# Order of masks, small steps and scores in the attention stage of a conv, attention and expert kernel

**Profile.** How to read it: one execution, slowest core, us unless ns; L and a number is a source line. 1 busy time by engine, 2 the same in 40 slices (tenths; PEclk the granted TensorE clock), 3 DMA queues, 4 the chain that set the end, 5 groups by cost and what they waited for, 6 DMA issues and landing times.

```text
span 476.7 us, 9083 instructions
## 1 busy us (share of the span) xinstructions
PE 437.0 (92%) x2982; PEld 303.7 (64%) x2982; DVE 348.0 (73%) x1090; ACT 282.1 (59%) x677; POOL 174.8 (37%) x304
## 2 busy tenths in 40 slices
PE   6998999999878988979999999999998888898996
PEld 4786777766467887969898954344444544445553
DVE  5288989867777657886988864637667879887673
ACT  3478766533557877747788876765674243343441
POOL 4400002203134563382884333415351354443441
PEclk9999999999989998979999999999999989999899
DMA  7300000000400000012120004112112122132141
GB/s 178 149 2 2 1 1 0 1 2 0 89 3 1 1 2 1 2 36 55 41 49 2 2 3 152 56 40 69 44 44 87 52 65 72 45 112 79 54 137 25
DMA packets 13567, 20.94 MB, mean 44 GB/s; under 512 B 4592, under 2 KB 6384, under 8 KB 13008
## 3 DMA queue, kind: packets, MB, share of 16 engines
q1 hardware_dynamic: 12896, 19.92, 14.8%
q10 hardware_dynamic: 624, 0.43, 0.3%
HBM read 19.62 MB, written 0.72 MB: 43 GB/s over the span
## 4 chain that ended last, share of the span: by engine, by line
PE 63%; DVE 19%; issue 6%; ACT 6%; POOL 3%; DMA 1%; SPq 0%; DVEq 0%; ACTq 0%; POOLq 0%
PE PS L2189 14%; PE PS L1885 7%; PE PS L1923 6%; PE PS L2200 5%; PE PS L2211 5%; PE PS L1944 3%; PE PS L2109 2%; PE PS L2121 2%; PE PS L2012 2%; PE PS L1843 2%; DVE QL L1477 2%; PE PS L2027 2%; DVE score_arena L1586 2%; PE PS L2059 2%; DVE prod L1332 1%
## 5 line engine op out<-in xcount | busy, mean ns | idle before, releaser
L2189 PE MATMUL PS<-YTs,WH 64*128 64x512 f32 x192 | 79.5, 439 | 1.1 <-ACT VV L1071 0.7
L2189 PE MATMUL PS<-YX,WH 64*128 64x512 f32 x192 | 79.5, 438 | 0.0
L735 POOL TENSOR_TENSOR pr<-pr 128x512 f32<-128x512 f32 x38 | 49.1, 1291 | 68.2 <-DVE pr L1639 42.3
L968 ACT ACTIVATE score_arena<-score_arena,nmx 128x128 f32<-128x128 f32 (+1 forms) x128 | 56.9, 446 | 22.4 <-DVE nmx L1586 21.9
L1071 ACT ACTIVATE VV<-PS 128x512 f32<-128x512 f32 x64 | 35.3, 594 | 46.9 <-PE PS L2189 46.8
L2189 PEld LDWEIGHTS PS<-YTs,WH 64*128 64x128 f32 x192 | 36.3, 189 | 29.9 <-ACT VV L1071 11.4
L1024 ACT ACTIVATE stage<-PS,wk 128x512 f32<-128x512 f32 x64 | 40.8, 684 | 21.6 <-PE PS L2189 21.4
L1752 DVE TENSOR_TENSOR stage<-VV,PS 128x512 f32<-128x512 f32 x64 | 41.7, 682 | 15.8 <-ACT VV L1071 10.1
L908 ACT ACTIVATE st_mem<-PS 128x512 f32<-128x512 f32 x72 | 36.9, 609 | 19.4 <-PE PS L1923 19.3
L2121 PE MATMUL PS<-cst,score_arena 128*128 128x128 f32 x192 | 34.1, 288 | 6.2 <-ACT score_arena L968 5.8
L2109 PE MATMUL PS<-YTs,QH 128*128 128x128 f32 (+1 forms) x128 | 39.0, 329 | 0.0
(11 more groups left out here) (280 smaller groups left out, 1130.0 us busy)
## 6 DMA issues: line engine op xcount, KB each, us to landing
QH<-gate_store SPq DMA_DIRECT2D x96, 128.0 KB, 2.9
stage<-in_wexp SPq DMA_DIRECT2D x6, 512.0 KB, 6.1
wk<-in_w SPq DMA_DIRECT2D x1, 1034.0 KB, 8.3
wa<-in_wat SPq DMA_DIRECT2D x1, 768.0 KB, 6.5
cst<-in_consts SPq DMA_DIRECT2D x1, 483.0 KB, 5.1
out<-X SPq DMA_DIRECT2D x14, 32.0 KB, 1.9
wc<-in_w SPq DMA_DIRECT2D x2, 183.5 KB, 5.1
score_arena<-in_wcv SPq DMA_DIRECT2D x2, 144.0 KB, 5.2
```

What stands on the lines that cost most here:

```text
L735: nc.gpsimd.tensor_tensor(acc[:, c % 2], acc[:, c % 2], weighted[:, u % 2], ALU.add).then_inc(acc_added, 1)
L968: ins = nc.scalar.activation(PR[:, s % 3, cols], MS[:, s % 3, cols], ACT.Exp, bias=nmx[:, s % 3, qt:qt + 1], scale=-1.0, accum_out=rsum[:, ...
L2189: ins = mm(PS[:, banks[i], :], w[hs, m, tiles[i] * P:(tiles[i] + 1) * P], ys[i][hs, cs], start=(k == 0), stop=(k == 2))
```

**Starting point.**

| what | value |
| --- | --- |
| time, median of 3 | 480.04 us |
| the profiled execution | 478.49 us, span 476.7 us |
| busy, whole span: PE, DVE, ACT, POOL | 92%, 73%, 59%, 37% |
| 128 to 142 us: PE busy, DVE busy, granted clock | 9.56 us, 9.86 us, 0.88 |
| 142 to 204 us | 56.08 us, 43.82 us, 0.97 |
| 204 to 212 us | 5.00 us, 6.44 us, 0.81 |
| 212 to 275 us | 60.98 us, 51.58 us, 0.97 |

**Computes.**

```python
x = x + deformable_conv(_gn(x))          # 3x3, offsets and mask from a conv
x = x + L1_conv(_gn(x))                  # conv, gates, 4x4 Sinkhorn matrix per image
t = _to_tokens(x)                        # 8 images, 256 tokens, 64 channels
t = t + attention(_ln_t(t))              # 8 heads, causal
t = t + expert_ffn(_ln_t(t))             # 8 experts, hidden 256, top 2
t = t + windowed_gate_sum(_ln_t(t))
t = t + expert_ffn(_ln_t(t))             # 16 experts, hidden 128, top 2

def sinkhorn_knopp(H_tilde, t_max=20):
    M = jnp.exp(H_tilde)
    for _ in range(t_max):
        M = M / jnp.sum(M, axis=-1, keepdims=True)
        M = M / jnp.sum(M, axis=-2, keepdims=True)
    return M

attn = jnp.einsum('bhqc,bhkc->bhqk', q, k) * SCALE
attn = jnp.where(causal_mask, -jnp.inf, attn)
attn = jax.nn.softmax(attn, axis=-1)
out = jnp.einsum('bhqk,bhkc->bhqc', attn, v)
```

**Patch.** VectorE: 8 half-steps of its own in place of 10, two of them placed earlier, among the steps ahead of the attention loop; in the loop the reciprocal that stood between the two masks stands behind both; the residuals of images 4 to 7 stand with the copy they need; the third norm's first part stands ahead of the fills of its step, and its last part two steps later. ScalarE: two copies of v stand earlier, ahead of the probabilities' copy in step 20 and ahead of the exponentials in step 30. TensorE: the scores of head s+1 stand ahead of the transposes of head s-1.

```diff
-DVE_HALVES = 10
+DVE_HALVES = 8
 POOL_HALVES = tuple(min(40, DVE_HALVES + 2 * s - (s > 3) - (s > 4)) for s in range(19))
-MID_INVERSE, END_INVERSE = [s for s in range(17) if s != 4], [s for s in range(15) if s != 3]
+MID_INVERSE, END_INVERSE = [s for s in range(18) if s != 4], [s for s in range(16) if s != 3]
...
             for s in range(STEPS + 1):
+                if s == 30:
+                    project(("v", 4, 0))
...
                     ins.then_inc(probs_ready, 1)
+                if s == 20:
+                    project(("v", 3, 0))
                 if s >= 1:
                     copy_probs(s - 1)
                 if s < STEPS:
                     for name in attention_fills(s):
-                        if name[0] in ("q", "v"):
+                        if name[0] in ("q", "v") and (s, name[2]) not in ((20, 0), (30, 0)):
                             project(name)
...
             ln_evac("yA", 0)
+            half_steps(1, 4, 5)
             add_conv(2)
             add_conv(3)
...
                 if name[0] == "q":
                     query_remainders(name)
-            half_steps(1, 4, DVE_HALVES)
+                    if name[2] == 0:
+                        half_steps(1, 5, 6)
+            half_steps(1, 6, DVE_HALVES)
             take_tokens(1)
...
                         dve.wait_ge(misc_free, FILL["cB", 0] + 1)
+                        second_residual(2)
+                        second_residual(3)
...
+                nc.vector.tensor_tensor_reduce(MS[:, s % 3, P:3 * P], PS[:, s % 2, P:3 * P], c_("causal"), -SCALE, 1e30,
+                                               ALU.add, ALU.min, nmx[:, s % 3, 1:2]).then_inc(masked_ready, 1)
                 if s in MID_INVERSE:
                     inverse()
-                nc.vector.tensor_tensor_reduce(MS[:, s % 3, P:3 * P], PS[:, s % 2, P:3 * P], c_("causal"), -SCALE, 1e30,
-                                               ALU.add, ALU.min, nmx[:, s % 3, 1:2]).then_inc(masked_ready, 1)
+                if s == 29:
+                    ln_center(3)
                 if s >= 1:
                     take_fills(s - 1)
-                if s == DIAG_AT + 1:
-                    second_residual(2)
-                    second_residual(3)
...
-                if s in (2, 21, 29):
-                    ln_center({2: 1, 21: 2, 29: 3}[s])
+                if s in (2, 21):
+                    ln_center({2: 1, 21: 2}[s])
...
-                if s in (5, 24, 32):
-                    ln_out({5: 1, 24: 2, 32: 3}[s], False)
+                if s in (5, 24, 34):
+                    ln_out({5: 1, 24: 2, 34: 3}[s], False)
...
             for s in range(STEPS + 2):
+                if s + 1 < STEPS:
+                    scores(s + 1)
                 if 1 <= s <= STEPS:
...
                     ins.then_inc(pT_ready, 1)
-                if s + 1 < STEPS:
-                    scores(s + 1)
```

**Forecast.** TensorE was taken to bound the attention stage. Gains of 2.1 + 3.5 + 2.0 + 1.0 + 3.0 = 11.6 us, less about 2 for new waits, gave 9.6 us: 480.0 to 470.4; predicted 470.5 us, range 466 to 476.

**Outcome.** Faster: a run takes 3.3% less time than it did.

The changed kernel took 463.62 us (median of 4 runs, 462.24 to 465.39) against 479.52 us for the kernel before (median of 4, one run more than in the table before): ratio 0.9674, 95% interval 0.9635 to 0.9714. The medians differ by 15.9 us, the profiled spans by 14.9 us (476.7 to 461.8).

The account below looks back on a forecast made before the run.

Parts of the forecast that it names:

- What bounds the stage: Attention stage: TensorE is fullest, 131.6 of 147 us; gain comes from its 15.4 us idle time and low-clock stretches.
- waits for probabilities: Attention stage: TensorE waits 5.8 us in 11 waits for probabilities; 3.5 us taken as gone.
- the 3.0 and 1.8 us for the copies of v: TensorE's waits for ScalarE's copies of v ahead of transposes: 2.0 and 1.0 us taken as gone.
- the start: Ahead of the attention loop: with two of six half-steps left, token copy and first mask come about 2.1 us earlier.
- The reciprocal between the masks: VectorE, attention loop: a reciprocal waiting for GpSimd, 0.55 us idle at 136.19; behind both masks it no longer delays probabilities.
- The 2 us deducted for new waits: About 2 us taken off the gain: VectorE's work is the same and still late in steps with a norm.
- The clock in the stage: Attention stage: about 7 us lost to low granted clock, of which 3 us taken as recovered.
- What follows should move up unchanged.: After the attention stage: no matmul is removed, and what follows should move up unchanged.
- 0.8 us more for the other engines: Attention loop: next head's scores ahead of the transposes give VectorE and ScalarE some 0.8 us more per head.

**Why the direction was right and the size too small.**

The forecast was 470.5 us, range 466 to 476; measured were 463.62 us, a gain of 15.9 us where 9.6 were forecast.

**What bounds the stage.** TensorE was said to be the bound, and its idle time and its clock the only sources of gain. That held: its idle time in the attention stage fell from 14.1 to 5.5 us and its busy time, for the same matmuls, from 131.7 to 127.7 us.

**The main cause.** TensorE's few long waits on copies, which VectorE's and ScalarE's order set, are shorter or gone, and with them most of the stretches at half clock. The largest is step 30, where TensorE waited 3.0 us for ScalarE's copy of v, which stood behind exponentials, which stood behind a mask that the third norm delayed. With the norm and the copies alone put back the kernel took 471.57 us, 8.0 us more, with the wait at 3.0 us again and 6.8 us at half clock behind it. With all of the change except TensorE's new order it took 464.03 us, so the moves on VectorE and ScalarE carry the gain; with TensorE's order alone it took 476.25 us. So half of the 15.9 us is shown to go with the norm and the copies (a part of it, 3.1 us in the profiled runs, as half clock in the expert stages); how the other half divides is not resolved.

**The waits, term by term.** Of the 5.8 us of waits for probabilities 3.5 were forecast as gone; 3.9 went. Of the 3.0 and 1.8 us for the copies of v, 2.0 and 1.0 were forecast; 2.2 and 1.0 went. For the start 2.1 us were forecast, from the token copy's wait of 2.2 us. Four small steps fewer at 0.6 us each, as the forecast had them, would be 2.4. Counted from the first scores, the copy came 2.3 us earlier and the first mask 1.8, and the wait fell from 2.2 to 0.2 us. But the loop also began 0.7 us later, at 132.3 us for 131.6. Why is not shown: in profiled runs of five variants it began at 130.9 to 131.9 us, with the small steps at their new place in four of them.

**The reciprocal between the masks.** It was said to wait 0.55 us for GpSimd between the two masks. That was the wrong row: the reciprocal with the 0.55 us ends a step, behind both of its masks. The one between them came next and waited 0.68 us, in the kernel before:

```profile
136.28 0.25 DVE L1582 CUSTOM_DVE_ANT_0 score_arena<-PS,cst 128x128 f32<-128x128 f32 x1
...
137.22 0.17 DVE L1315 RECIPROCAL mn<-mn 8x4 f32<-8x4 f32 x1 [0.68 <-POOL mn L645]
137.31 0.38 DVE L1586 CUSTOM_DVE_ANT_0 score_arena<-PS,cst 128x256 f32<-128x256 f32 x1
```

The mechanism was right, as that wait held back the second mask. The waits for GpSimd stayed, though: VectorE spent 9.0 us in them in the stage for 11.2, and the one at a step's end, 0.87 us at 135.28 us of the changed kernel for 0.55, holds back the next step's first mask as it did before. With this reciprocal alone put back between the masks the kernel took 466.38 us.

**The 2 us deducted for new waits.** This step failed. It was argued that VectorE, with the same work, would still be late in the steps with a norm. Its work is the same (109.8 and 109.2 us in the stage), but the norm's first part now runs in a gap of 0.85 us in which VectorE had stood for ScalarE: from the mask of step 29 to that of step 30 it is 3.25 us where it was 4.4. TensorE's idle time fell by 8.7 us in the stage, about the sum of the terms (8.6) with nothing taken off. That the two agree so well is in part luck: with TensorE's order alone 1.6 of 2.5 us of lost idle time came back as busy time.

**The clock in the stage.** This term was too small. 3.0 us were forecast as recovered; busy time fell by 3.9 us, and without the busy time that TensorE's new order adds (1.6 us by the run with that order alone) the fall would be some 5.5 us. Before, 13.6 us of the stage ran at half clock, after it 2.9. Which share of the stage's gain is waits and which is clock is open by that 1.6 us; their sum, 12.6 us for 145.8 to 133.2, is not.

**"What follows should move up unchanged."** This step failed too, by 3.0 us. The expert stages took 199.3 us before and 196.3 after, with the same idle time (16.64 and 16.60 us). Before, two stretches of 3.4 us there ran at half clock (389.8 and 441.0 us), each behind two short waits of 0.6 to 0.9 us; after, none did. In eight profiled kernels a stretch like these cost about 1.5 us. The short waits were there in both kernels, as TensorE's before and after show for the first pair:

```profile
388.07 0.66 PE L2012 MATMUL PS<-cst,Y 128*128 128x128 f32 x4 [0.85 <-DVE Y L1447]
389.42 0.71 PE L2040 MATMUL PS<-sw,YTs 128*128 128x32 f32 x4 [0.69 <-ACT YTs L1001]
```

```profile
PE PS L2020 <- DVE Y L1451: 0.8, 1, 0.8
PE PS L2048 <- ACT YTs L1005: 0.7, 1, 0.7
```

**The sum.** The profiled spans differ by 14.9 us, 5.3 more than the 9.6 forecast: 2.0 for the deduction, 3.0 for the expert stages, 0.9 for the clock in the stage and 0.1 for the waits, less 0.7 for the later start.

So a part of the gain is where the clock's stretches happen to fall. The changed kernel's four runs had mean clocks of 0.994, 0.995, 0.991 and 0.998 and spans of 461.8, 461.8, 463.6 and 460.4 us: span times clock is 459.0 to 459.5 us each time. (It is not so constant in other kernels: 458.0 to 461.9 us with the small steps put back.) The Trainium skill, "TensorE: Matmul & The Clock Gate", section "What's actually happening", says that the activity window runs free of the kernel's start, so that the same kernel may meet it differently. The four different clocks of one kernel fit that; no run here shows the window itself. Whether the changed kernel meets fewer such stretches in its expert stages by its new timing or by chance stays open: profiled runs of the five variants of it had none, one, or, in three of them, two there.

**Whether TensorE's order mattered.** The forecast gave each head 0.8 us more for the other engines by it. Alone it took 3.3 us out of the waits for probabilities and 0.65% off the time, and shortened the stage by 0.8 us in the profiled run. So the 3.5 us forecast for these waits came true as waits and not as time. On top of the rest it took TensorE's idle time from 136 to 265 us from 7.6 to 5.5 us, but its busy time there rose from 121.4 to 123.5 us at full clock, and the medians with and without it (463.62 and 464.03 us) can't be told apart.

**What the parts add up to.** Put back one at a time, by medians: norm with copies 8.0 us, small steps ahead of the loop 3.0, reciprocals between the masks 2.8, TensorE's order 0.4: 14.2 of the 15.9 us. By the ratios to the kernel before, run again beside each, they are 7.4, 1.9, 2.4 and 0.6 us. Only the first of the four is clear of the scatter. In the profiled runs the expert stages, with two stretches at half clock in place of none, make 3.1 us of the first, 3.1 of the second and 3.4 of the third. The residuals' new place was not put back by itself.

**What to carry to other kernels.**

When an engine is 90% busy and waits in a few places, follow each long wait back through all its links before costing it: here TensorE's wait on ScalarE ended at a norm on VectorE two links away. Put movable work of an engine ahead of an instruction that is known to wait, not behind it; that moved a mask by 1.2 us, and the kernel was 6.6 us faster for it, with the copies of v at their old place: 1.2 us is the wait, and most of the rest is half clock, behind the wait and later. Count each wait of 2 to 3 us of TensorE with the half-clock stretch that may follow (here none to three times 3.4 us, at about 1.5 us each), and give that part of a forecast its own, wider range, as stretches also come and go behind short waits that a change doesn't touch.

**What the runs showed of the hardware.**

- A stretch of 3.4 us at half clock came behind two short waits of 0.85 and 0.69 us in the kernel before; behind the same two waits in the changed kernel none came. Nor did one follow two waits of 1.2 and 1.8 us, with the copies of v alone put back, or a wait of 2.0 us with TensorE's order alone changed, though the same wait of 2.0 us was followed by one in the kernel before and with the small steps put back. All three waits of 3.0 us had 6.8 or 10.2 us at half clock with them.
- A stretch of 3.4 us at half clock cost about 1.5 us of TensorE's busy time: in the expert stages of eight profiled kernels it was 179.6 to 179.7 us with none, 181.0 to 181.1 with one and 182.7 to 183.0 with two.
- VectorE's square of 128x256 elements took 0.95 us where the norm was late and 0.49 us in the changed kernel. In the first, GpSimd was in its differences of two SBUF operands:

```profile
199.04 4.34 POOL L744 TENSOR_TENSOR WL<-stage,WH 128x256 fp32r<-128x256 f32 x6
```

```profile
199.52 2.86 POOL L744 TENSOR_TENSOR WL<-stage,WH 128x256 fp32r<-128x256 f32 x4
```

The square ran from 199.78 us in the first, inside them, and from 199.22 to 199.71 us in the second, mostly ahead of them. The Trainium skill, "GPSIMD Engine Reference", section "1. Specifications", says that GpSimd shares its SBUF interfaces with VectorE and contends with VectorE's instructions of two SBUF inputs. The two durations agree, though no run here changed that alone.
